# Window attention on one core: four heads weighed in one step, their denominators from halves added on VectorE

## The edit

Pairs of heads are taken in the order 0, 1, 2 in place of 1, 0, 2. The weighing of the pairs 0 and 1 becomes one call, `weigh_four`, behind the third transposed scores: four column tiles hold four heads' values. VectorE adds the two halves of their probabilities (`add_halves`, twice a window), and TensorE multiplies the sums by ones in `sum_four`, at the end of the step. The third pair is weighed as before. One logarithm of 128 partitions replaces two of 64. The exponentials of pairs 0 and 1 wait for the last window's `sum_four`. To make room, `max_rows` has one buffer instead of two, `wv_hi` and `wv_lo` are stored tighter (the padding columns of the product that nobody reads hold other numbers), and `ones` is a part of `one_half`.

```diff
@@ -38,7 +38,7 @@
 PIX_AT, NORM_AT = (-13, -12, -10, -8), (-12, -10, -9, -7)
 BACK_AT = (-11, -9, -8, -6)
 
-PAIR_OF = (1, 0, 2)
+FOUR = 4
 FIRST = LOAD_AT[0]
 RSTD_STEPS = 9
 EDGE = 2 * WIN
...
@@ -174,10 +174,11 @@
         st = [sb(f"st{i}", [97, 2, 2 * HEADS, SEQ], F32R) for i in range(SLOTS)]
         v_sb = sb("v_sb", [128, 2, 2, C])
         prob = sb("prob", [128, HEADS, 2 * SEQ])
+        half_sum = sb("half_sum", [128, FOUR, SEQ])
         rinv = sb("rinv", [128, 2 * SEQ])
         o_sb = sb("o_sb", [128, 2, 2, SEQ])
         neg_max = sb("neg_max", [128, 2, 2 * HEADS])
-        max_rows = sb("max_rows", [2 * HEADS, 2, 128], F32R)
+        max_rows = sb("max_rows", [2 * HEADS, 128], F32R)
         row_stats = sb("row_stats", [128, 2, 6, 6])
         row_tmp = sb("row_tmp", [128, 5, 6])
         pix_stats = sb("pix_stats", [W, 2, QROWS, 6])
...
@@ -403,26 +411,42 @@
                                            slot[:, k % 2, h, :], start=True, stop=True)
                     mm.then_inc(t_full, 1)
 
-                def weigh(turn, k, p):
-
+                def weigh_four(turn, k):
 
                     v = BODY * turn + k
-                    pe.wait_ge(exp_done, 3 * v + p + 1)
-                    if p == 0:
-                        wait(pe, o_ready, v)
-                    pair = PAIR_OF[p]
-                    at = pair % 2 * 2 * HD
-                    cols = slice(pair // 2 * SEQ, (pair // 2 + 1) * SEQ)
+                    pe.wait_ge(exp_done, 3 * v + 2)
+                    wait(pe, o_ready, v)
+                    for half in range(2):
+                        for h in range(FOUR):
+                            mm = pe.matmul(ps_o[h * HD:(h + 1) * HD, 0:SEQ], v_sb[:, k % 2, half, h * HD:(h + 1) * HD],
+                                           prob[:, h, half * SEQ:(half + 1) * SEQ], start=(half == 0),
+                                           stop=(half == 1), tile_position=(0, h * HD))
+                    mm.then_inc(four_weighed, 1)
+
+                def sum_four(turn, k):
+
+
+                    v = BODY * turn + k
+                    pe.wait_ge(halves_added, 2 * (v + 1))
+                    pe.wait_ge(max_copied, v + 2)
+                    for h in range(FOUR):
+                        mm = pe.matmul(ps_r[h * HD:(h + 1) * HD, 0:SEQ], ones, half_sum[:, h, :], start=True, stop=True,
+                                       tile_position=(0, h * HD))
+                    mm.then_inc(four_summed, 1)
+
+                def weigh_pair(turn, k):
+
+
+                    v = BODY * turn + k
+                    pe.wait_ge(exp_done, 3 * (v + 1))
                     for half in range(2):
                         for a in range(4):
-                            h = 2 * pair + a % 2
-                            first = (at if a < 2 else 2 * HD - at) + a % 2 * HD
-                            bank = ps_o if a < 2 or p == 2 else ps_r
-                            left = v_sb[:, k % 2, half, h * HD:(h + 1) * HD] if a < 2 else ones[:]
-                            mm = pe.matmul(bank[first:first + HD, cols], left,
+                            h, first = FOUR + a % 2, a * HD
+                            left = v_sb[:, k % 2, half, h * HD:(h + 1) * HD] if a < 2 else ones
+                            mm = pe.matmul(ps_o[first:first + HD, SEQ:2 * SEQ], left,
                                            prob[:, h, half * SEQ:(half + 1) * SEQ], start=(half == 0),
                                            stop=(half == 1), tile_position=(0, first))
-                    mm.then_inc(weighed[p], 1)
+                    mm.then_inc(pair_weighed, 1)
 
                 def max_turn(turn, k):
                     v = BODY * turn + k
...
@@ -486,23 +510,21 @@
                     if k >= 0:
                         scores_t(turn, k, 1)
                     scores(turn, k + 1, 2)
-                    if k >= 0:
-                        weigh(turn, k, 0)
                     for group in groups_beside(k, BACK_AT):
                         for part in range(2):
                             turn_back(turn, group, part)
                     if k >= 0:
                         scores_t(turn, k, 2)
+                        weigh_four(turn, k)
                     if k + 1 >= 0:
                         max_turn(turn, k + 1)
-                    if k >= 0:
-                        weigh(turn, k, 1)
                     if pair_beside(k, 1) is not None:
                         project(turn, pair_beside(k, 1), 1)
                     for group in groups_beside(k, TURN_AT):
                         turn_rows(turn, group, 0)
                     if k >= 0:
-                        weigh(turn, k, 2)
+                        weigh_pair(turn, k)
+                        sum_four(turn, k)
                     for group in groups_beside(k, TURN_AT):
                         turn_rows(turn, group, 1)
 
...
@@ -525,17 +547,16 @@
                     v = BODY * turn + k
                     act.wait_ge(t_full, 3 * v + p + 1)
 
-                    wait(act, weighed[p], v)
-                    pair = PAIR_OF[p]
-                    act.activation(prob[:, 2 * pair:2 * pair + 2, :].rearrange("p h s -> p (h s)"), ps_t[:], ACT.Exp,
+                    wait(act, pair_weighed if p == 2 else four_summed, v)
+                    act.activation(prob[:, 2 * p:2 * p + 2, :].rearrange("p h s -> p (h s)"), ps_t[:], ACT.Exp,
                                    scale=SCALE).then_inc(exp_done, 1)
 
                 def copy_max(turn, k):
                     v = BODY * turn + k
                     act.wait_ge(max_turned, v + 1)
 
-                    wait(act, max_in, 16 * (v - 1))
-                    act.activation(max_rows[:, k % 2, :], ps_max, ACT.Copy).then_inc(max_copied, 1)
+                    wait(act, max_in, 16 * v)
+                    act.activation(max_rows[:], ps_max, ACT.Copy).then_inc(max_copied, 1)
 
                 def copy_pixels(turn, group, half):
                     bank, ps = full(turn, f"turn{half}", group)
...
@@ -573,19 +594,18 @@
 
                     act.wait_ge(max_copied, BODY * turn + k + 1)
                     row = st[k // 2 % SLOTS][96:97, k % 2, 0:HEADS, :].bitcast(F32)
-                    act.dma_start(row.rearrange("p h (a n) -> p (h a) n", a=2), max_rows[:, k % 2, :].bitcast(F32)
+                    act.dma_start(row.rearrange("p h (a n) -> p (h a) n", a=2), max_rows[:].bitcast(F32)
                                   ).then_inc(max_in, 16)
 
                 def logarithms(turn, k):
                     v = BODY * turn + k
-                    act.wait_ge(weighed[1], v + 1)
+                    act.wait_ge(four_summed, v + 1)
                     wait(act, o_ready, v)
-                    act.activation(rinv[0:2 * HD, 0:SEQ], ps_r[2 * HD:4 * HD, 0:SEQ], ACT.Ln)
-                    act.activation(rinv[2 * HD:4 * HD, 0:SEQ], ps_r[0:2 * HD, 0:SEQ], ACT.Ln)
+                    act.activation(rinv[:, 0:SEQ], ps_r[:, 0:SEQ], ACT.Ln)
 
                 def reciprocals(turn, k):
                     v = BODY * turn + k
-                    act.wait_ge(weighed[2], v + 1)
+                    act.wait_ge(pair_weighed, v + 1)
                     act.activation(rinv[0:2 * HD, SEQ:2 * SEQ], ps_o[2 * HD:4 * HD, SEQ:2 * SEQ], ACT.Ln
                                    ).then_inc(ln_done, 1)
                     act.wait_ge(ln_done, v + 1)
...
@@ -681,9 +701,14 @@
                     if k < 0:
                         return
                     dve.wait_ge(s_full, 3 * (BODY * turn + k) + p + 1)
-                    pair = PAIR_OF[p]
-                    dve.tensor_reduce(neg_max[:, k % 2, 4 * pair:4 * pair + 4], ps_s[:].rearrange("p (a t) -> p a t", a=4),
+                    dve.tensor_reduce(neg_max[:, k % 2, 4 * p:4 * p + 4], ps_s[:].rearrange("p (a t) -> p a t", a=4),
                                       AX.X, ALU.max, negate=True).then_inc(s_maxed, 1)
+
+                def add_halves(turn, k, p):
+
+                    dve.wait_ge(exp_done, 3 * (BODY * turn + k) + p + 1)
+                    dve.tensor_tensor(half_sum[:, 2 * p:2 * p + 2, :], prob[:, 2 * p:2 * p + 2, 0:SEQ],
+                                      prob[:, 2 * p:2 * p + 2, SEQ:2 * SEQ], ALU.add).then_inc(halves_added, 1)
 
                 def output(turn, k):
                     v = BODY * turn + k
...
@@ -698,12 +723,16 @@
                     if k >= 1:
                         output(turn, k - 1)
                     maxima(turn, k + 1, 1)
+                    if k >= 0:
+                        add_halves(turn, k, 0)
                     if k + 1 >= 0:
                         values(turn, k + 1)
                     for c in (0, 2):
                         if pair_beside(k, c) is not None:
                             qk_lower(turn, pair_beside(k, c), c)
                     maxima(turn, k + 1, 2)
+                    if k >= 0:
+                        add_halves(turn, k, 1)
                     for group in groups_beside(k, BACK_AT):
```

(30 more changed lines are left out.)

## What the kernel has to compute

```python
def attention_layer(x, Wq, Wk, Wv, gamma, beta):     # windows: step 14, 9 x 9 of them in each of 4 images
    lx = windows(x)                                  # (324, 256 pixels, 192 channels)
    lx = layernorm(lx) * gamma + beta
    q, k, v = (heads(lx @ w.T) for w in (Wq, Wk, Wv))  # 6 heads of 32
    attn = softmax(q @ k.T * 192 ** -0.5)            # (324, 6, 256, 256)
    out = attn @ v
    return scatter_add(out) / COUNT                  # each pixel by the number of its windows
x = x + attention_layer(layernorm_over_channels(x), ...)
x = x + experts(layernorm_over_w(x), ...)            # not touched
```

## Where the time went without the edit

| | before |
|---|---|
| median of three runs | 5386.39 us (5383.11 to 5389.84) |
| the profiled execution | 5380.67 us, its span 5378.9 us |
| TensorE matmuls busy | 5087.3 us (95%) |
| VectorE busy | 4027.0 us (75%) |
| ScalarE busy | 3782.6 us (70%) |
| GpSimd busy | 3396.5 us (63%) |
| granted clock of TensorE, mean | 0.988 |

### One profiled run, no edit

How to read it: one execution, slowest core, us unless ns; L and a number is a source line. 1 busy time by engine, 2 the same in 40 slices (tenths; PEclk the granted TensorE clock), 3 DMA queues, 4 the chain that set the end, 5 groups by cost and what they waited for, 6 DMA issues and landing times. The chain is left out here.

```text
span 5378.9 us, 141339 instructions
## 1 busy us (share of the span) xinstructions
PE 5087.3 (95%) x39981; PEld 3897.9 (72%) x39981; DVE 4027.0 (75%) x9968; ACT 3782.6 (70%) x8436; POOL 3396.5 (63%) x6621
## 2 busy tenths in 40 slices
PE   4999999999999999999999999997999999999999
PEld 3777676676766766776766776766888888888887
DVE  4766676666766766666666766767999999999998
ACT  2777677676776776776776777775777777777777
POOL 5555564555555555555555555555888888888888
PEclk9999999999999999999999999998999999999999
DMA  3666666666666666666666666662111111111111
GB/s 78 160 167 157 162 158 157 166 161 157 158 162 158 163 160 160 161 163 158 157 163 150 165 168 154 161 164 74 64 57 61 60 60 63 57 61 63 57 61 59
DMA packets 342696, 678.47 MB, mean 126 GB/s; under 512 B 70111, under 2 KB 109275, under 8 KB 341918
## 3 DMA queue, kind: packets, MB, share of 16 engines
q1 hardware_dynamic: 334118, 667.77, 48.8%
q10 hardware_dynamic: 7800, 2.01, 0.2%
HBM read 172.05 MB, written 108.53 MB: 52 GB/s over the span
## 5 line engine op out<-in xcount | busy, mean ns | idle before, releaser
L685 DVE TENSOR_REDUCE neg_max<-ps_s 128x4 f32<-128x1024 f32 x975 | 1189.2, 1220 | 576.0 <-PE ps_s L385 555.8
L530 ACT ACTIVATE prob<-ps_t 128x1024 f32<-128x1024 f32 x972 | 995.1, 1024 | 506.5 <-PE ps_t L401 484.5
L1280 ACT ACTIVATE scaled<-ps_y,gate 128x128 f32<-128x128 f32 x3072 | 874.8, 375 | 431.5 <-PE ps_y L1222 422.7
L422 PE MATMUL ps_o<-prob,v_sb 128*32 128x256 f32 x7776 | 1027.8, 385 | 15.9 <-ACT prob L530 15.8
L1414 DVE SCALAR_TENSOR_TENSOR part<-ps_y,gate,part 128x128 f32<-128x128 f32 x2304 | 786.3, 341 | 32.0
L401 PE MATMUL ps_t<-st 97*128 97x256 f32 x3888 | 668.3, 294 | 57.3 <-DMA st<-max_rows 56.5
L385 PE MATMUL ps_s<-st 96*128 96x256 f32 x3900 | 666.0, 293 | 46.6 <-issue 25.5
L401 PEld LDWEIGHTS ps_t<-st 97*128 97x128 f32 x3888 | 544.4, 190 | 200.6 <-DMA st<-max_rows 107.0
L422 PE MATMUL ps_r<-prob,ones 128*32 128x256 f32 x5184 | 685.2, 385 | 0.0
L422 PEld LDWEIGHTS ps_o<-prob,v_sb 128*32 128x32 f32 x7776 | 366.8, 109 | 384.5 <-issue 89.9
L667 DVE SCALAR_TENSOR_TENSOR nat<-ps_w,qk_bias,nat 128x512 fp32r<-128x512 f32 x492 | 366.4, 745 | 366.4 <-ACT nat L569 366.4
(11 more groups left out here) (178 smaller groups left out, 12143.9 us busy)
## 6 DMA issues: line engine op xcount, KB each, us to landing
st<-nat SPq DMA_DIRECT2D x1312, 192.0 KB, 4.0
st<-nat SPq DMA_DIRECT2D x1312, 96.0 KB, 3.2
t_in<-mixed SPq DMA_DIRECT2D x101, 512.0 KB, 3.5
out_dram<-t_out SPq DMA_DIRECT2D x192, 256.0 KB, 2.0
y<-in_x_dram SPq DMA_DIRECT2D x152, 256.0 KB, 2.8
acc<-in_x_dram SPq DMA_DIRECT2D x148, 256.0 KB, 3.1
mixed<-acc SPq DMA_DIRECT2D x111, 256.0 KB, 2.7
mixed<-acc SPq DMA_DIRECT2D x185, 128.0 KB, 2.5
```

What stands on the lines that cost most here:

```text
L422: mm = pe.matmul(bank[first:first + HD, cols], left, prob[:, h, half * SEQ:(half + 1) * SEQ], start=(half == 0), stop=(half == 1), tile_po ...
L530: act.activation(prob[:, 2 * pair:2 * pair + 2, :].rearrange("p h s -> p (h s)"), ps_t[:], ACT.Exp, scale=SCALE).then_inc(exp_done, 1)
L685: dve.tensor_reduce(neg_max[:, k % 2, 4 * pair:4 * pair + 4], ps_s[:].rearrange("p (a t) -> p a t", a=4), AX.X, ALU.max, negate=True).then ...
L1280: last = act.activation(scaled[:, p, slot % 2, e - ON_DVE, :], ps_y[y][1][:, (e - ON_DVE) * D:(e - ON_DVE + 1) * D], ACT.Copy, scale=gate[ ...
```

## Expected

TensorE was taken to bound the attention; its 140 us saving was eaten by the exposed exponential, and VectorE's additions cost 49 us net, giving 5435 us, range 5330 to 5530 us, with 0.64 for slower by over 0.2%.

## Measured

Change in run time: +3.0%.

The kernel after took 5548.56 us, the median of four runs (5544.14 to 5558.82), beside 5388.11 us before (5383.11 to 5394.29). The ratio is 1.0299, 95% interval 1.0285 to 1.0313: 160 us slower, beyond the forecast range of 5330 to 5530 us. The profiled execution has a span of 5557.0 us and a mean granted clock of 0.977.

A forecast was written before the change was run, and what follows sets the result against it.

The forecast's parts named there:

- TensorE bounds the attention: Attention part, 324 windows of about 10.7 us: TensorE busy 287.96 of 300 us, VectorE 208.31, softmax chain close beside.
- TensorE saves two rounds of column tiles: A window's weighing calls shrink from twelve rounds to ten, saving TensorE about 0.44 us a window, 140 us in all.
- the exposed second exponential: Before the third transposed scores, no longer covered by the first weighing: TensorE idles 0.42 us a window on average, eating the saving.
- its other side: Third exponential and row of maxima earlier, TensorE's gaps shrink, half of 140 us stays: about 5315 us; faster by over 0.2%: 0.27.
- Two additions at 681 ns each: VectorE gets two 512-column additions a window, priced by the output product's 681 ns: about 1.35 us a window.
- The additions make banks come late: First addition delays values, projections' lower halves and third maxima in VectorE's queue; TensorE waits, 0.15 us a window net, 49 us.

## Afterwards

### Why the kernel became slower, and where the prediction missed

The kernel lost 160 us (5388.11 to 5548.56 us, ratio 1.0299) because VectorE's first addition of the two halves reads both operands from SBUF at the moment when GpSimd adds a window to the accumulator. While that instruction of GpSimd runs, the addition does not move: begun at 2001.31 us it ended at 2002.80, 0.55 us after GpSimd's end. In 183 of 324 windows it begins inside the accumulation. Over the whole trace the first additions took 1.09 us in the mean, the second ones 0.70 us. With the same addition in the same place, but with zeros in PSUM in place of the second half, the first additions took 0.68 us and the kernel 5383.45 us. So the collision is worth 165 us, all of the loss.

The "SBUF — State Buffer" page of the Trainium skill, section "SBUF: two separate sides", states that VectorE and GpSimd share one pair of ports under an exclusive lock held for a whole instruction, and that a VectorE operation with two SBUF inputs needs it against a GpSimd operation that reads SBUF. The traces agree for GpSimd's wide additions: 0.68 us with one SBUF input under GpSimd's accumulation, 1.22 and 1.49 us with two. They do not for a small one: 97 additions of VectorE with two SBUF inputs began inside GpSimd's 1.34 us power of six columns, which reads both its inputs from SBUF, with at least 0.4 us of it left, and took 0.68 us in the mean. There the measurement decides: that instruction did not hold VectorE up.

The path from there: in VectorE's queue stand behind that addition the values, the lower half of a projection, which frees TensorE's bank, and the third maxima. TensorE's transposes waited 196 us for the lower half (0.6 us before), up to 2.2 us at a time. Of this wait 51 us came with the new order, as they stand in the kernel without the additions too; with the PSUM operand it was 126 us, so 75 us are the addition's at that place and 70 us the collision's. The third maxima and the row of maxima account for 26 us more of TensorE's waits (70.2 us, 44.1 us with the PSUM operand). And TensorE's matmuls, the same in both kernels, were busy for 4986.2 us with the collision and 4913.8 us without it, 72 us more at the lower clock that followed the waits.

Point by point:

- TensorE bounds the attention, with the softmax chain close beside it. Right: VectorE had 3.3 us of idle time a window, and yet 0.4 us more in one of its instructions cost the kernel 0.5 us a window (165 us over 324 windows). Idle time in the sum is not slack at a given place.
- TensorE saves two rounds of column tiles, 140 us; the exposed second exponential costs 137 us; the two cancel. The mechanism was right, the balance was not. With the first weighing late in the kernel before, and nothing else changed, the time was 5490.57 us beside 5392.37: 98 us, not 137. With the whole change but no additions on VectorE, which leaves half of the keys out of four heads' denominators, it was 5307.55 us. From that late weighing to this kernel are 183 us, not 140; the saved rounds, the merged logarithm and the other moves are in it and were not taken apart (TensorE's busy time fell by 171 us between the two). Together TensorE's and ScalarE's side gained 85 us where nothing was forecast. The forecast gave 5315 us as its other side, for gaps of TensorE that shrink. Without the additions the kernel comes close to that time; whether by that route was not tested.
- Two additions at 681 ns each, 1.35 us a window. This is the step that failed. The price was taken from the output product, 512 columns wide as well, but with one operand in PSUM and one in SBUF. That instruction cannot show the collision. The additions took 896 ns in the mean, and the first of each window 1.09 us.
- The additions make banks come late; 49 us in all. The right mechanism, mis-sized in its term: the additions cost 241 us (5307.55 to 5548.56 us). 76 of these are the additions free of the early collision, 165 the collision. The direction of the forecast was right, its 5435 us was 114 us too low. Even this distance has luck in it: the additions cost 192 us more than forecast, and TensorE's side, at 85 us gained, hid part of that.
- The forecast said nothing of TensorE's clock. Its mean fell from 0.988 to 0.977, and in the 4 us after a wait of 1.68 us it was 0.57. If the levels are 1.0 and 0.5 of full speed, half speed lasted 2 x 0.023 x 5557 = 256 us after and 2 x 0.012 x 5379 = 129 us before, so by this estimate the lower clock cost at most half of the 127 us between, some 64 us. The 72 us of longer busy time above are near it. So the clock is a part of the 165 us in this kernel, but it was not isolated, and it follows from the waits: with the PSUM operand the clock is 0.989. A loss of this size can also come about without it: the kernel before with the two additions took 5554.67 us at a clock of 0.991. "TensorE: Matmul & The Clock Gate" in the Trainium skill, Part 1, says that activity releases a throttle which is the default; these rows agree in the direction.

The place in the queue is a cure, not the cause. With both additions behind the third maxima, where GpSimd has as a rule finished, the kernel took 5378.33 us, 0.24% faster than before; the additions were then 724 ns in the mean. With the first one behind the lower half, but ahead of the third maxima, it took 5403.97 us.

### What to carry to other kernels

Price an added VectorE instruction from a row with the same kinds of operands, not only the same width: here two operands in SBUF met GpSimd's wide additions, and one in PSUM did not. When such an instruction must be added, look at what GpSimd runs at that point of the timeline, above all where VectorE's own result has just released it, and put the instruction where GpSimd is quiet, behind everything that frees a buffer for the bounding engine. A share of 70% to 80% busy says little about what a delay costs; ask which instruction stands behind it in the queue, and who waits for that one.

### What the runs showed of the hardware that was not expected

- A 128x512 addition of VectorE with both inputs in SBUF took 0.68 us alone, and up to 1.99 us beside GpSimd; where it began inside GpSimd's 128x512 accumulation (183 times) it ended 0.54 to 0.63 us after it. With one input in PSUM it took 0.68 us in the middle of a 1.30 us accumulation of GpSimd.
- GpSimd's 128x6 power, 1.34 us long and with both inputs in SBUF, did not delay such an addition: 97 of them that began inside it took 0.68 us in the mean.
- GpSimd is held up the other way round too: the second of its two additions over 768 columns took 1546 ns in the mean after, and 1469 ns before; a small one took 0.43 us, not 0.20, under VectorE's addition at 2018.00 us, and ended 0.06 us after it.

```profile
2018.00 0.68 DVE L710 TENSOR_TENSOR half_sum<-prob 128x512 f32<-128x512 f32 x1
2018.31 0.43 POOL L147 TENSOR_TENSOR row_tmp<-row_tmp 128x6 f32<-128x6 f32 x1
```

- TensorE's clock fell to its lower level after a wait of 1.68 us: it was 1.00 until the wait ended, 0.57 in the mean of the next 4 us, and eight transposes took 1.74 us. After a wait of 0.87 us, in the run with the PSUM operand, they took 1.09 us.
